# Five mask instructions of a graph attention kernel, moved from VectorE to GpSimd in pieces

**Trace summary.** How to read it: one execution, slowest core, us unless ns; L and a number is a source line. 1 busy time by engine, 2 the same in 40 slices (tenths; PEclk the granted TensorE clock), 3 DMA queues, 4 the chain that set the end, 5 groups by cost and what they waited for, 6 DMA issues and landing times. The chain is left out here.

```text
span 3052.3 us, 87932 instructions
## 1 busy us (share of the span) xinstructions
PE 2615.8 (86%) x33229; PEld 1302.2 (43%) x33229; DVE 2733.1 (90%) x8803; ACT 2828.7 (93%) x6226; POOL 153.2 (5%) x339
## 2 busy tenths in 40 slices
PE   4998888998889898888988889888888988888775
PEld 2343443535335353443535345353443535344242
DVE  4799989999999999999999999999999999998866
ACT  1999999999999999999999999999999999999966
POOL 2000000000000000000000000000000000000000
PEclk9999999999999999999999999999999999999988
DMA  1000000000000000000000000000000000000000
GB/s 38 2 27 1 19 12 19 13 1 20 12 19 13 15 16 2 19 12 19 13 1 20 12 19 13 15 16 2 19 13 19 13 1 20 12 2 12 1 13 4
DMA packets 30481, 39.39 MB, mean 13 GB/s; under 512 B 3048, under 2 KB 19824, under 8 KB 30064
## 3 DMA queue, kind: packets, MB, share of 16 engines
q1 hardware_dynamic: 30064, 33.78, 3.3%
HBM read 21.19 MB, written 4.19 MB: 8 GB/s over the span
## 5 line engine op out<-in xcount | busy, mean ns | idle before, releaser
L1106 PE MATMUL bank<-relu_s,slot_w 128*32 128x512 f32 (+3 forms) x16384 | 1136.2, 407 | 58.1 <-ACT relu_s L734 27.1
L734 ACT ACTIVATE relu_s<-y4b,y_biasb 128x512 f32<-128x512 f32 (+12 forms) x1560 | 779.1, 615 | 0.0
L734 ACT ACTIVATE relu_s<-y4a,y_biasa 128x512 f32<-128x512 f32 (+12 forms) x1560 | 774.8, 606 | 0.0
L1106 PEld LDWEIGHTS bank<-relu_s,slot_w 128*32 128x32 f32 x16384 | 421.8, 111 | 599.9 <-issue 303.8
L965 DVE TENSOR_SCALAR relu_s<-y4a,y_biasa 128x448 f32<-128x448 f32 (+12 forms) x1768 | 539.0, 373 | 14.2 <-ACT y_biasa L709 10.7
L965 DVE TENSOR_SCALAR relu_s<-y4b,y_biasb 128x448 f32<-128x448 f32 (+12 forms) x1768 | 539.5, 372 | 0.0
L862 DVE CUSTOM_DVE_ANT_0 ul<-ul,bank 128x512 f32<-128x512 f32 x576 | 382.6, 679 | 72.2 <-ACT ul L785 68.5
L794 ACT ACTIVATE ul<-ul,nmaxl 128x512 f32<-128x512 f32 x512 | 379.8, 763 | 0.9 <-DVE nmaxl L862 0.9
L785 ACT ACTIVATE ul<-bank 128x512 f32<-128x512 f32 x576 | 342.9, 627 | 13.6 <-PE bank L1106 11.4
L1060 DVE SCALAR_TENSOR_TENSOR acc<-ul,rinvl,acc 128x512 f32<-128x512 f32 x448 | 332.5, 742 | 1.0
L1106 PE MATMUL bank<-h_te,h_ak 128*128 128x512 f32 x512 | 275.4, 623 | 21.8 <-ACT score L670 15.4
(11 more groups left out here) (201 smaller groups left out, 3301.7 us busy)
## 6 DMA issues: line engine op xcount, KB each, us to landing
h_ak<-in_adj SPq DMA_DIRECT2D x16, 1024.0 KB, 5.4
x_in<-in_x SPq DMA_DIRECT2D x16, 256.0 KB, 2.9
mask_l<-mask_1a SPq DMA_DIRECT2D x8, 512.0 KB, 3.1
out<-x_out SPq DMA_DIRECT2D x16, 256.0 KB, 2.3
mask_l<-mask_1b SPq DMA_DIRECT2D x8, 512.0 KB, 3.1
wa_quad<-in_L_gnn_Wa SPq DMA_DIRECT2D x16, 0.1 KB
w_sb<-in_L_gnn_W SPq DMA_DIRECT2D x3, 64.0 KB
ak_row<-in_L_gnn_a SPq DMA_DIRECT2D x4, 0.5 KB
```

What stands on the lines that cost most here:

```text
L734: s.activation(relu_at(r, h), y4[odd][:, h, GROUP * q:NODES], ACT.Relu, bias=y_bias[odd][:, h, r:r + 1]).then_inc(relu_act, 1)
L1106: return T.matmul(o, l, r, start=start, stop=stop, skip_group_check=True)
```

**Old kernel.**

| what | value |
|---|---|
| median of 3 runs | 3061.53 us (3061.22 to 3061.56) |
| the profiled execution's own time | 3054.11 us |
| its span | 3052.3 us |
| TensorE busy | 2615.8 us (86%) |
| VectorE busy | 2733.1 us (90%), 8803 instructions |
| ScalarE busy | 2828.7 us (93%), 6226 instructions |
| GpSimd busy | 153.2 us (5%), 339 instructions |
| ScalarE's relus (L734) | 779.1 + 774.8 us |
| VectorE's relus (L965) | 539.0 + 539.5 us |
| adjacency load, from issue to landing | 5.4 us, 16 times |

**Task.**

```python
h = relu(layernorm(x)); x = x + L0(h, adj)
h = relu(layernorm(x)); x = x + L1(h, adj)
h = relu(layernorm(x)); x = x + L2(h, adj)
h = relu(layernorm(x)); x = x + L3(h, adj)
# L0: alpha = -9e15; for k in 0..3: alpha = where(adj == k + 1, leaky((h * a_k) @ h.T), alpha)
#     softmax(alpha) @ h
# L1: e = sum_k Wa[h, k] * leaky(x_i + x_j)[k]; e = where(adj > 0, e, -inf); softmax(e) @ x
# L2, L3: scores from two projections, masked where adj <= 0, softmax, weighted sum
```

**Patch.** The five mask instructions of 2048 columns on VectorE become twenty of 512 columns on GpSimd, tile by tile. For tile 0 to 3 `mask_one` and the three `is_kind` are made, then the four tiles of `mask_1`. Sixteen pieces are placed 44 to 15.5 us before the batch's period starts, the four of `mask_1` at -9 to -2.7 us. Waits count pieces instead of whole instructions, and layer 0 waits for the masks of its own tile.

```diff
     "dve": {
-        "masks first": (7.485, 22.992, 25.719, 25.72, 25.721),
...
-        "masks": (-3.709, 3.825, 10.561, 11.709, 11.71),
...
     "pool": {
+        "masks first": (0.00, 1.90, 3.80, 5.70, 7.60, 9.50, 11.40, 13.30, 15.20, 17.10, 19.00, 20.90, 22.80, 24.70, 26.60, 28.50, 30.40, 32.30, 34.20, 36.10),
+        "masks": (-44.00, -42.10, -40.20, -38.30, -36.40, -34.50, -32.60, -30.70, -28.80, -26.90, -25.00, -23.10, -21.20, -19.30, -17.40, -15.50, -9.00, -6.90, -4.80, -2.70),
...
             def load_adj(k):
-                since(sp, masks0_ready, k * KINDS)
-                since(sp, mask1_ready, k)
+                since(sp, masks0_ready, k * KINDS * TILES)
+                since(sp, mask1_ready, k * TILES)
...
+            def masks(k, odd):          # on GpSimd
+                for t in range(TILES):
+                    of = adj_i[:, t, :]
+                    yield
+                    if t == 0:
+                        pool.wait_ge(adj_in, 16 * k + 16)
+                    early_taken(pool, k - 1, f"score{KINDS - 1}.{t}")
+                    g.tensor_scalar(mask_one[:, t, :], of, 1, 1.0, ALU.is_equal, ALU.subtract).then_inc(masks0_ready, 1)
+                    for n in range(1, KINDS):
+                        yield
+                        g.tensor_scalar(is_kind[:, n - 1, t, :], of, n + 1, None, ALU.is_equal).then_inc(masks0_ready, 1)
+                for t in range(TILES):
+                    yield
+                    if t == 0:
+                        since(pool, mask_ready, (k - 1) * GROUPS)
+                        since(pool, maskl_in, 16 * (k - 1))
+                    g.tensor_scalar(mask_1[odd][:, t, :], adj_i[:, t, :], 0, NEG, ALU.is_le,
+                                    ALU.mult).then_inc(mask1_ready, 1)
...
                 for n in range(1, KINDS):       # VectorE, layer 0
                     yield
-                    if t == 0:
-                        dve.wait_ge(masks0_ready, k * KINDS + n + 1)
+                    dve.wait_ge(masks0_ready, KINDS * (k * TILES + t) + n + 1)
...
                     if n == 0:                  # VectorE, front: h_ak
                         early_taken(dve, k, "turn0")
-                        dve.wait_ge(mask1_ready, k + 1)
+                        dve.wait_ge(mask1_ready, (k + 1) * TILES)
...
-            def masks(k, odd):          # on VectorE
-                yield
-                dve.wait_ge(adj_in, 16 * k + 16)
-                for t in range(TILES):
-                    early_taken(dve, k - 1, f"score{KINDS - 1}.{t}")
-                v_.tensor_scalar(mask_one[:, :, :], adj_i, 1, 1.0, ALU.is_equal,
-                                 ALU.subtract).then_inc(masks0_ready, 1)
-                for n in range(1, KINDS):
-                    yield
-                    v_.tensor_scalar(is_kind[:, n - 1, :, :], adj_i, n + 1, None,
-                                     ALU.is_equal).then_inc(masks0_ready, 1)
-                yield
-                since(dve, mask_ready, (k - 1) * GROUPS)
-                since(dve, maskl_in, 16 * (k - 1))
-                v_.tensor_scalar(mask_1[odd][:, :, :], adj_i, 0, NEG, ALU.is_le,
-                                 ALU.mult).then_inc(mask1_ready, 1)
```

**After the run.** Change in run time: +3.3%.

| | before | after |
|---|---|---|
| median, us | 3061.38 (3061.12 to 3061.56, 4 runs) | 3163.73 (3161.94 to 3164.56, 4 runs) |
| ratio | | 1.033, 95% interval 1.0314 to 1.0345 |
| span of the profiled execution, us | 3052.3 | 3162.3 |
| VectorE's relus (L965, after L966) | 539.0 + 539.5 us | 598.3 + 597.0 us |
| one batch, start of `h_ak` to start of `h_ak`, mean from batch 3 to batch 15 (the first is 0) | (2610.01 - 413.75) / 12 = 183.0 us | (2714.26 - 457.42) / 12 = 188.1 us |

What follows compares the result with a forecast made beforehand. The prediction took ScalarE to set the pace, with VectorE close behind. Its sum was 3061.5 us, plus 32 us for VectorE work added by held relus, minus 3 us in the first batch: 3090 us, range 3025 to 3155.

Steps and rivals of the forecast that it cites:

- A piece should cost 0.6 to 0.8 us.: Each of twenty added GpSimd pieces was to take 0.6 to 0.8 us, 12 to 16 us a batch.
- Ample room before the masks are needed.: GpSimd's pieces, 12 to 16 us a batch, were to finish well before the masks are needed; no wait was counted.
- The first batch may save some 3 us: At the start GpSimd could begin on the adjacency while VectorE prepares weights, saving some 3 us.
- Each piece holds VectorE for about 0.5 us, 10 us a batch against 6.1 removed.: Pieces exclude VectorE's relus: 20 x 0.5 = 10 us added against 6.1 removed, so VectorE gains 4 us of work a batch.
- About half of it, 2 us a batch, on the path.: Of VectorE's 4 us of extra work a batch, about half was to reach the end: 2 us, or 32 us in all.
- The last relu blocks of a batch are VectorE's alone and TensorE waits for them.: At a batch's end VectorE alone does the relus and TensorE waits, so its 12 us slack would not absorb everything.
- A batch takes about 170 us.: In the steady part a batch was taken as about 170 us, with ScalarE busy 163.59 us and VectorE 157.85 us.
- The slack of 12 us in 170: VectorE was taken to have 12 us of slack in a batch of about 170 us.

**Why the prediction was right in direction and too low.**

The forecast was 3090 us, 3025 to 3155; the kernel took 3163.73 us, 102 us more than before. That it would be slower, and that GpSimd's pieces would hold up VectorE's relus, was right. The price of a piece was not, and with it the forecast missed two costs: the wait for the late masks and the late start.

**The main cause.** The change moves 6.1 us a batch of work off VectorE and puts twenty GpSimd pieces of mostly 1.5 to 2.1 us each beside VectorE's fast relus (those with one input), some of which then wait for them. With twenty such pieces a batch that nobody needs put beside the kernel before, and its masks left on VectorE, the kernel took 3170.59 us against 3062.35. In the changed kernel the relus alone grew by 116.8 us. In terms, as far as the trace and the runs can part them (they overlap, and add up to about 97 of the 102 us):

- the sixteen pieces for layer 0, net of the 4.9 us a batch that they free: 2.8 us in each steady batch, some 42 us, from the run with `mask_1` back on VectorE (3119.34 us);
- the four `mask_1` pieces, which come too late for `h_ak`: 27 us, 2.1 us in each steady batch. With the copy that these pieces wait for issued ahead of the output's store, the wait was gone from the steady batches and the kernel took 3137.03 us;
- the start, about 28 us: the fourth batch's `h_ak` came 43.7 us late, and three batches at the steady 5.1 us are 15 of it. With the first batch's masks back on VectorE the kernel took 3142.81 us, 21 us less. The rest is put down to the second batch's layernorm, which waited 23.7 us for its power (the GpSimd instruction for 1 / sqrt of the variance), as that stands behind sixteen pieces in GpSimd's order. No run took this rest away alone; with unused pieces of half the size the wait was 14.0 us in place of 24.5, and the second batch's `h_ak` 3.7 us late in place of 17.2.

**Step by step.**

- "A piece should cost 0.6 to 0.8 us." Wrong, by two to three times: 1.50 us (one operation) and 1.93 us (two operations) with VectorE idle, 1.8 to 2.1 us on average. The estimate went by an affine select over 1024 bf16 columns (1.09 us) and by casts of 64 columns. An affine select of 512 bf16 columns did take 0.73 us in the kernel before; the instructions here are comparisons of int32. A second operation added 0.43 us for 512 columns. How much of the rest is the int32 input and how much the comparison, no run parts. This is the step that failed, and the next two failed with it.
- "Ample room before the masks are needed." Wrong. Four `mask_1` pieces in series last 8 to 9 us and can only start once a copy has landed that stands behind a store in the queue. VectorE's single instruction of 1.2 us ran after the same copy, had ended before `h_ak` was due and waited for nothing; the pieces ended up to 4.9 us after `h_ak` could have begun. The sum had nothing for this wait, against 27 us.
- "The first batch may save some 3 us." Wrong in sign. Twenty pieces in series last about 34 us (four times 1.93 + 4.51, and 7.93) where VectorE took 6, and VectorE stood idle for 20.1 us of them: the first `h_ak` came 18.3 us later, the second 29.7. The measured time lies 9 us outside the range; this term alone, about +28 us in place of -3, is more than that.
- "Each piece holds VectorE for about 0.5 us, 10 us a batch against 6.1 removed." Near: the relus grew by 116.8 us, 0.39 us for each of the 300 pieces from the second batch on, or 7.8 us a batch; with unused pieces all of VectorE's busy time grew by 0.46 us a piece. But it is no even share: of 834 one-input relus beside pieces 356 were held, for 0.35 us each, and the others kept their time. The size for the piece and the size for the hold were guessed apart, and with unused pieces of 256 columns both fell: 1.15 us a piece in place of 1.96, and 0.18 us of relu time in place of 0.39.
- "About half of it, 2 us a batch, on the path." Near in size for the sixteen pieces for layer 0 (2.8 us), by luck, as the share does not hold: in the changed kernel VectorE was busy only 1.7 us a batch longer ((2758.6 - 2733.1) / 15), and each steady batch took 5.1 us longer, 3.0 with the wait at `h_ak` away. In the one batch that was looked at, the masks were taken from the last 22 us before `h_ak`, and the sixteen pieces fell 61 to 28 us before it, where ScalarE went from 28.83 to 26.56 us busy in 30 us. That work saved in one stretch did not pay in full for work added in another is read from this; no run put the sixteen pieces in another stretch.
- "The last relu blocks of a batch are VectorE's alone and TensorE waits for them." In the same batch VectorE's last relus for a layer are the two-input ones, which kept their 546 ns. The relus that were held stand ahead of them, where ScalarE still does relus too. The forecast put the loss on the wrong relus.
- "A batch takes about 170 us." It took 183.0 us. The slack of 12 us in 170 was that of a shorter stretch than a batch; what the runs show as absorbed is 2.5 to 3 us of lost VectorE time a batch.

**How the two engines share.** That the pieces and the relus exclude each other was guessed from a cast that took 0.52 us in one place and 0.24 in another. In the kernel before, the last two casts in the slow place had VectorE idle beside them and took 0.24 us too, so the guess that VectorE was in the way fits. The Trainium skill ("SBUF — State Buffer", section "SBUF: two separate sides") says that GpSimd and VectorE share one pair of ports, which a VectorE instruction in its two-port form needs. The trace agrees that one-input relus and pieces meet there or in some such place: relus of 128 to 224 columns rose from at most 332 to up to 726 ns beside pieces. By the same section of the Trainium skill, whoever comes first keeps the pair for the whole instruction. Here the measurement differs: beside pieces of 1.5 to 2 us no relu was delayed by more than about 0.45 us, 478 of 834 kept their time to within 80 ns, and thirteen of them took 5.28 us in place of 3.06, not three or four times as long. The same section of the Trainium skill names VectorE instructions with two inputs from SBUF as contending with a GpSimd instruction that reads SBUF. The trace shows this, with GpSimd as the one that waits: three `is_kind` took 7.69 us in place of 4.51 beside two-input relus, which kept their 546 ns.

**What to carry to other kernels.**

Moving elementwise work from VectorE to an idle GpSimd is priced by GpSimd's time for the same operation and element types, and by what VectorE runs beside it: here 512 int32 columns cost 1.5 to 2 us there and, beside one-input relus, 0.4 us on VectorE, against the 0.3 us that they had cost on VectorE itself. Count saved and added work by stretch, not over the period, and look for what stands behind the new work in an engine's fixed order, at the start above all. If an added piece must wait for a buffer, see which transfer frees it and what stands ahead of that in its queue.

**What the runs showed of the hardware.**

- GpSimd takes 1.50 us for one operation on 512 int32 columns and 1.93 us for two, with VectorE idle. With 256 columns it is 0.85 and 1.07 us: 2.5 and 3.3 ns a column, and about 0.2 us whatever the columns. For two operations an 8-bit result took as long as a bf16 one.
- Its hold on VectorE's one-input relus is partial and comes in portions: of 834 such relus beside pieces of 512 columns 356 were held, for 0.35 us each, nearly all at a piece's start or end. Beside unused pieces of 256 columns as many were held (384, against 376 beside unused pieces of 512), for 0.15 us in place of 0.34. That is 0.39 and 0.18 us of relu time a piece.
- VectorE's two-input relus were hardly held (two of 130 beside pieces), and stretched three of GpSimd's pieces from 4.51 to 7.69 us.
- With unused pieces beside this kernel 2.5 to 3 us a batch of lost VectorE time disappeared in slack. This is most of why half the disturbance cost a sixth of the time (19 us against 108).
